# Identity made on the chip, maxima subtracted by GpSimd, style in the prologue

**Trace summary.** One profiled execution on the slowest core, in us unless ns is written; L12 is line 12 of the kernel. 1 busy time (PEld: TensorE's weight loads), 2 busy tenths in 40 slices (PEclk: granted clock), 3 DMA queues, 4 the chain that ended last, 5 costly groups with the idle time before them and its releaser, 6 DMA issues.

```text
span 69.6 us, 2081 instructions; the slowest of 8 cores (68.4 to 69.6 us)
## 1 busy us (share of the span) xinstructions
PE 64.2 (92%) x700; PEld 49.9 (72%) x700; DVE 49.7 (71%) x223; ACT 46.1 (66%) x142; POOL 38.5 (55%) x60
## 2 busy tenths in 40 slices
PE   3998999899999899699999999999999999999960
PEld 1334963775568855547896599889799999899950
DVE  5249588893999698559789978466689949508840
ACT  0606238837999979999991227899359899369100
POOL 6200007988999973069979997016835185613200
DMA  0889999999999999800000000000000000100001
GB/s 0 190 173 227 260 307 311 306 348 306 349 314 307 316 339 360 323 12 0 9 0 5 0 0 0 0 9 0 0 14 0 0 0 0 47 0 0 0 0 38
DMA packets 3081, 8.47 MB, mean 122 GB/s; under 512 B 480, under 2 KB 1456, under 8 KB 2816
## 3 DMA queue, kind: packets, MB, share of 16 engines
q1 hardware_dynamic: 2832, 8.02, 37.2%
q10 hardware_dynamic: 240, 0.34, 2.1%
HBM read 8.23 MB, written 0.13 MB: 120 GB/s over the span
## 4 chain that ended last, share of the span: by engine, by line
PE 62%; DVE 13%; ACT 11%; DMA 5%; issue 5%; ACTq 0%; DVEq 0%
PE bank L725 5%; PE bank L895 5%; DMA vec_sb<-in_vecs 5%; PE bank L897 5%; PE bank L896 5%; PE bank L865 5%; PE bank L864 5%; PE bank L866 5%; ACT probs L493 3%; DVE negs L1243 3%; PE bank L612 3%; PE bank L629 2%; DVE pT_low L1252 2%; ACT L422 2%; PE bank L891 2%
## 5 line engine op out<-in xcount | busy, mean ns | idle before, releaser
L533 ACT ACTIVATE hide<-bank,vec_sb 128x128 f32<-128x128 f32 x64 | 17.3, 398 | 5.1 <-PE bank L866 3.7
L372 POOL TENSOR_TENSOR hide_low<-hide 128x512 bf16<-128x512 f32 x8 | 9.3, 1162 | 10.4 <-ACT hide L533 10.4
L612 PE MATMUL bank<-idle 128*128 128x512 bf16 x34 | 11.3, 460 | 1.2 <-DVE idle L1027 1.2
L356 POOL TENSOR_TENSOR rstd<-mv,neghalf 128x1 f32<-128x1 f32 x8 | 4.8, 600 | 12.9 <-DVE mv L1200 12.8
L895 PE MATMUL bank<-w_sb,hide 128*128 128x128 bf16 x64 | 11.7, 219 | 0.0
L897 PE MATMUL bank<-w_sb,hide_low 128*128 128x128 bf16 x64 | 11.7, 219 | 0.0
L896 PE MATMUL bank<-w_low,hide 128*128 128x128 bf16 x64 | 11.6, 217 | 0.0
L865 PE MATMUL bank<-hT,w_low 128*128 128x128 bf16 x60 | 10.7, 218 | 0.0
L864 PE MATMUL bank<-hT,w_sb 128*128 128x128 bf16 x60 | 10.7, 218 | 0.0
L866 PE MATMUL bank<-hT_low,w_sb 128*128 128x128 bf16 x60 | 10.7, 217 | 0.0
L493 ACT ACTIVATE probs<-negs,negmax 128x128 f32<-128x128 f32 x32 | 10.1, 394 | 0.3 <-DVE negmax L1243 0.3
(11 more groups left out here) (207 smaller groups left out, 159.1 us busy)
## 6 DMA issues: line engine op xcount, KB each, us to landing
w_sb<-in_experts SPq DMA_DIRECT2D x8, 512.0 KB, 17.1
bias_sb<-in_bias SPq DMA_DIRECT2D x2, 1024.0 KB, 11.2
mat_sb<-in_mats SPq DMA_DIRECT2D x1, 516.0 KB, 16.2
mat_sb<-in_mats SPq DMA_DIRECT2D x1, 256.0 KB, 5.4
mat_sb<-in_mats ACTq DMA_DIRECT2D x1, 240.0 KB, 3.9
sml_sb<-in_smls SPq DMA_DIRECT2D x1, 203.1 KB, 6.5
mat_sb<-in_mats SPq DMA_DIRECT2D x1, 192.0 KB, 6.0
mat_sb<-in_mats SPq DMA_DIRECT2D x1, 160.0 KB, 6.3
```

Source lines behind the costliest of these rows:

```text
L372: pool.tensor_tensor(hide_low[:, slot, :], hide[:, slot, :], high(hide[:, slot, :]), ALU.subtract).then_inc(s_hl_pool, 1)
L533: ins = act.activation(hide[:, slot, col], up_bank(n)[:, col], ACT.Relu, bias=vec("exp_b1", e * FC + c, 1))
L612: pe.matmul(region, idle[:, 0:128], idle[:, 0:region.shape[-1]], start=True, stop=True)
```

**Starting point.**

| | before |
|---|---|
| median of 3 runs | 71.29 us (71.05 to 73.09) |
| the profiled execution | 71.38 us |
| its span, slowest core | 69.6 us (cores 68.4 to 69.6) |
| busy TensorE / VectorE / ScalarE / GpSimd | 92% / 71% / 66% / 55% |
| granted clock of TensorE, all cores | 1.00 |
| HBM read | 8.23 MB |

**Reference program.**

```python
h = rotate_pairs(x, theta, phi)                       # layer 0
z = h + up(expert[idx](gelu(h @ down.T + b)) + emb)   # layer 1: adapter
h = layernorm(z)
m = layernorm(h) * (1 + scale(t)) + shift(t)          # layer 2: t -> sin/cos -> silu -> W_ada
s = q @ k.T / sqrt(8) + bias; s[mask] = -1e30         # 16 heads of 8
h = m + softmax(s) @ v @ Wo + bo
h = h + gelu2(layernorm(h) @ W1 + b1) @ W2 + b2       # gelu2(x) = x * sigmoid(1.702 x)
n = instance_norm(layernorm(h))                       # layer 3
sty = mlp(subj_emb[subject_id])                       # relu, linear, relu, linear
r = n * (softplus(sty[:D]) + 1e-8) + sty[D:]
y = sum over top 2 of 8 experts: gate_e * (relu(r @ W1_e + b1_e) @ W2_e + b2_e)
out = h + y
```

**Patch.** Neither the identity nor the matrix of the pair rotation is loaded any more; GpSimd makes both from an iota. The columns `before` and `exp_b1` move from the first load to a late one. Zero products take a constant of zero in place of a tile that VectorE cleared. In steps 1, 2 and 3 of attention GpSimd subtracts the maxima, and ScalarE takes one exponential of 512 columns in place of four of 128. The style products have 128 columns (each of the two columns repeated 64 times) and come in the prologue, but for the last of them. The orders of all four engines change; the lists of TensorE, VectorE and GpSimd are cut here.

```diff
-WIDE = 1
+WIDE = 64
 VEC, NVEC = table(
...
-    ("freq", 1), ("sign", 1), ("iota_p", 1), ("e16", 4), ("down_b", 1),
+    ("freq", 1), ("sign", 1), ("other", 1), ("iota_p", 1), ("e16", 4), ("down_b", 1),
...
-    ("before", E * E), ("exp_b1", E * FC))
 MAT, NMAT = table(
-    ("adapt_w", 128), ("rep_a", A), ("down_w", A), ("down_swap", A), ("ident", 128), ("turned", 128),
+    ("rep_a", A), ("down_w", A), ("down_swap", A), ("adapt_w", 128),
...
+    ("before", E * E), ("exp_b1", E * FC))
 # gpsimd
             def identity():
-                pool.wait_ge(s_early, 16)
+                pool.iota(distance[:, :], [[1, 128]], base=0, channel_multiplier=-1).then_inc(p_distance, 1)
+                pool.wait_ge(p_distance, 1)
+                pool.tensor_scalar(ident, distance[:, :], 0.0, None, ALU.is_equal).then_inc(p_ident, 1)
+                pool.wait_ge(s_vec, 16)
+                pool.tensor_scalar(turned[:, :], distance[:, :], vec("other"), vec("sign"), ALU.is_equal, ALU.mult).then_inc(p_turned, 1)
+            def shifted(s):
+                b, g = divmod(s, GROUPS)
+                heads = slice(g * HG, (g + 1) * HG)
+                pool.wait_ge(s_max, s * 2 + 2)
+                pool.tensor_tensor(negs[:, b, heads, :], negs[:, b, heads, :], negmax[:, b, heads].unsqueeze(2).to_broadcast([128, HG, S]),
+                                   ALU.subtract).then_inc(s_shift, 1)
+            identity()
             constants()
+            masked()
             inverse_root(0, 0)
-            masked()
+            identity_short()
+            inverse_root(0, 1)
             inverse_root(1, 0)
...
+            weights1_low(0)
+            shifted(1)
+            shifted(2)
+            shifted(3)
             weights2_low(0)
 # scalar
+            def exps_whole(s):
+                b, g = divmod(s, GROUPS)
+                heads = slice(g * HG, (g + 1) * HG)
+                act.wait_ge(s_shift, up_to(s, SHIFTED))
+                act.activation(probs[:, b, heads, :].rearrange("p h s -> p (h s)"), negs[:, b, heads, :].rearrange("p h s -> p (h s)"),
+                               ACT.Exp, scale=-1.0).then_inc(s_exp, 2)
             time_silu()
+            subject_out()
+            style_first_out()
+            style_second_out()
             tables("natural_log_exp_and_others")
+            style_third_out()
             queries(0, 0)
-            subject_out()
             queries(0, 1)
+            style_values()
             queries(0, 2)
+            style_exp()
             queries(0, 3)
+            exps(0)
+            style_log()
             values(0)
-            style_first_out()
-            exps(0)
-            style_second_out()
-            exps(1)
             turned_high(0)
-            style_third_out()
-            exps(2)
+            exps_whole(1)
+            queries(1, 0)
+            exps_whole(2)
             turned_high(1)
-            style_values()
-            exps(3)
+            queries(1, 1)
+            exps_whole(3)
+            queries(1, 2)
             turned_high(2)
-            queries(1, 0)
             turned_high(3)
...
 # tensor
-            pe.wait_ge(p_idle, 1)
-            filler(P[3][:, :], 11)
+            filler(P[3][:, :], 9)
             adapter_chosen()
             adapter_bias()
-            filler(P[3][:, :], 1)
             adapter_down(0)
             adapter_up()
+            adapter_down(1)
             adapter_turn(0)
+            adapter_out(0)
+            subject()
+            adapter_turn(1)
+            adapter_out(1)
+            filler(P[3][:, :], 3)
+            embedding_products()
+            style_first()
+            masks(0)
+            masks(1)
+            style_second()
...
 # vector: stats, moments, centred, scaled, normed of the second sequence
 # now stand ahead of maxima(0); ff, route and gated sums moved by a place or two
```

More of the change, by code:

```diff
@@ L60 @@
     ("idx", 3 * NB), ("angle", 2 * NB), ("offset", 2 * NB), ("offset_turns", 2 * NB), ("half", NB), ("half_turns", NB),
-    ("freq", 1), ("sign", 1), ("iota_p", 1), ("e16", 4), ("down_b", 1),
+    ("freq", 1), ("sign", 1), ("other", 1), ("iota_p", 1), ("e16", 4), ("down_b", 1),
     ("b_scale", 1), ("b_shift", 1), ("bq", 1), ("bk", 1), ("g2", 1), ("beta2", 1), ("ln_g", 1), ("ln_b", 1),
-    ("hyp_b1", 1), ("hyp_b2", 1), ("sty_b1", 1), ("sty_g", 1), ("sty_b", 1), ("bv", 1), ("head4", HG),
+    ("hyp_b1", 1), ("hyp_b2", 1), ("sty_b1", 1), ("sty_g", 1), ("sty_b", 1), ("bv", 1), ("head4", HG))
+MAT, NMAT = table(
+    ("rep_a", A), ("down_w", A), ("down_swap", A), ("adapt_w", 128),
+    ("W_ada", 2 * D), ("gamma_rows", D), ("beta_rows", D), ("Wq", D), ("Wk", D), ("Wv", D),
+    ("Wo", D), ("sty_w1", SH // 2), ("hyp_w2", SH), ("W1", FF), ("W2", FF), ("router_w", E),
     ("before", E * E), ("exp_b1", E * FC))
-MAT, NMAT = table(
-    ("adapt_w", 128), ("rep_a", A), ("down_w", A), ("down_swap", A), ("ident", 128), ("turned", 128),
-    ("W_ada", 2 * D), ("gamma_rows", D), ("beta_rows", D), ("Wq", D), ("Wk", D), ("Wv", D),
-    ("Wo", D), ("sty_w1", SH // 2), ("hyp_w2", SH), ("W1", FF), ("W2", FF), ("router_w", E))
 ADA_AT, QKV_AT, STY_AT, LATE = MAT["W_ada"][0], MAT["Wq"][0], MAT["Wo"][0], MAT["W1"][0]
 SML, NSML = table(
-    ("expert_b", A), ("domain_emb", A), ("subj", SE), ("ident32", A), ("up_w", D), ("hyp_w1", SH),
+    ("expert_b", A), ("domain_emb", A), ("subj", SE), ("up_w", D), ("hyp_w1", SH),
     ("sty_w2", 2 * D), ("pick", ROWS), ("b1_rep", 128), ("rows_rep", D))
@@ L99, in sml @@
             return sml_sb[0:rows, SML[n][0] + j:SML[n][0] + j + (SML[n][1] if w is None else w)]
-        ident = mat("ident")
+        distance = sb("distance", [128, 128], I32)
+        ident_sb, turned = sb("ident_sb", [128, 128]), sb("turned", [128, 128])
+        ident = ident_sb[:, :]
         ident_bf = sb("ident_bf", [128, 128], BF16)
         maskneg = sb("maskneg", [128, T], BF16)
-        idle = sb("idle", [128, 512], BF16)
+        zero = nc.const_aps.tensor(0.0, (128, 1), F32).bitcast(BF16)[:, 0:1]
         idf = sb("idf", [128, 3 * NB])
@@ L234, in build @@
         s_w = [sem(f"s_w{e}") for e in range(E)]
-        p_idle, p_ones, p_zero, p_zero_t, p_sty0, p_vones, p_half, p_eps, p_bf, p_mask, p_pick = [
-            sem(n) for n in ("p_idle", "p_ones", "p_zero", "p_zero_t", "p_sty0", "p_vones", "p_half", "p_eps", "p_bf", "p_mask", "p_pick")]
+        p_ones, p_zero, p_zero_t, p_sty0, p_vones, p_half, p_eps, p_distance, p_ident, p_turned, p_bf, p_mask, p_pick = [
+            sem(n) for n in ("p_ones", "p_zero", "p_zero_t", "p_sty0", "p_vones", "p_half", "p_eps", "p_distance", "p_ident", "p_turned", "p_bf", "p_mask", "p_pick")]
         p_idf, p_a, p_t, p_idc, p_valid, p_oh4, p_hot_e, p_hots, p_invalid, p_hot_s, p_picked, p_passed = [
@@ L252, in build @@
         s_q, s_k, s_v, s_qT, s_kbd, s_vh, s_vl = [sem(n) for n in ("s_q", "s_k", "s_v", "s_qT", "s_kbd", "s_vh", "s_vl")]
-        s_score, s_max, s_exp, s_pt, s_hi, s_lo = [sem(n) for n in ("s_score", "s_max", "s_exp", "s_pt", "s_hi", "s_lo")]
+        s_score, s_max, s_shift, s_exp, s_pt, s_hi, s_lo = [sem(n) for n in ("s_score", "s_max", "s_shift", "s_exp", "s_pt", "s_hi", "s_lo")]
         s_cx, s_rsum, s_ctxv, s_tc, s_ctxT, s_z2 = [sem(n) for n in ("s_cx", "s_rsum", "s_ctxv", "s_tc", "s_ctxT", "s_z2")]
@@ L266, in build @@
         LOW_ON_DVE = (1, 3, 5, 7, 9, 11, 13, 15)
+        SHIFTED = (1, 2, 3)
         def up_to(n, mine):
@@ L372, in hidden_low @@
                 pool.tensor_tensor(hide_low[:, slot, :], hide[:, slot, :], high(hide[:, slot, :]), ALU.subtract).then_inc(s_hl_pool, 1)
+            identity()
             constants()
+            masked()
             inverse_root(0, 0)
-            masked()
+            identity_short()
+            inverse_root(0, 1)
             inverse_root(1, 0)
-            identity()
-            biases()
-            inverse_root(0, 1)
+            biases_loaded()
+            biases_split()
+            inverse_root(1, 1)
+            biases_placed()
+            weights1_low(0)
+            shifted(1)
+            shifted(2)
+            shifted(3)
             weights2_low(0)
-            weights1_low(0)
-            inverse_root(1, 1)
+            weights1_low(1)
             weights2_low(1)
-            weights1_low(1)
             weights1_low(2)
             weights2_low(2)
+            weights2_low(3)
+            inverse_root(2, 0)
             weights1_low(3)
+            weights1_low(4)
+            weights2_low(4)
             style_scales()
[L390 to L393, removed]
             weights2_low(5)
+            inverse_root(3, 0)
             weights1_low(5)
-            inverse_root(3, 0)
-            weights2_low(6)
             weights1_low(6)
             inverse_root(4, 0)
+            weights2_low(6)
             weights2_low(7)
+            inverse_root(2, 1)
             weights1_low(7)
-            inverse_root(2, 1)
             hidden_low(0)
@@ L527, in hidden @@
```

(190 more changed lines are left out.)

52 lines of the change are left out of this document (21 added, 31 removed).

**Effect.** The kernel now needs 1.6% less time.

Over runs interleaved with the kernel before, the changed kernel takes 0.984 of its time (95% interval 0.980 to 0.988), which is about 70.1 us against 71.2 us. The ratio leaves out the 16 of 20 executions in which at least one core took 69.2 to 69.9 us and rests on the other four, of 69.59 to 70.31 us. Over all 20 executions the medians are level: 71.24 us (69.59 to 71.85) against 71.22 us (70.88 to 73.09). There were 25 cores of 69.2 to 69.9 us, all with a recorded clock of 1.00.

A forecast was written before the change was run, and what follows sets the result against it. ScalarE was taken to set the pace from 16 to 37 us. Gains of 1.9, 0.8 and 0.4 us sum to 3.1; 1.2 taken back leaves 1.9, hence 69.4 us, range 67.9 to 71.3 us.

The forecast's parts named there:

- the case of no clear change: Whole kernel: a time within 2% of the kernel before, chance 0.35.
- The pace of ScalarE: Attention, 16 to 37 us: ScalarE sets the pace; steps 1 to 3 fall from about 1.2 to 0.55 us each, some 1.9 us.
- The hop through GpSimd: Attention steps 1 to 3: GpSimd subtracts at about 1.05 us, adding a hop of latency before each of three exponentials.
- Smaller first loads: Start of the kernel: vector table 72 to 24.5 KB, load beside it 240 to 112 KB, 0.4 us gained.
- Style in the prologue: Seven style instructions of ScalarE leave the attention stage for its waits in the prologue, 0.8 us gained.
- The sum of 1.9 us after what is given back: Whole kernel: 3.1 us off the path, 1.2 us taken back, leaving 1.9 us of gain, 69.4 us.
- hops and absorption: Costs within 1.2 us taken back: GpSimd's latency before three exponentials, and TensorE absorbing part of what ScalarE frees.
- strongest way to a loss: Prologue: style chain's five TensorE-ScalarE turns, hops about 0.4 us, delay queries and first scores over 2.5 us; about 71.8 us.

**Why the time came out at 0.984 and not at the 69.4 us forecast.**

The main cause of the measured outcome: the change takes 2.0 to 2.4 us off the cores whose TensorE runs at full clock (core 0: 66.6 instead of 69.0 us), about 1.5 us of it by the merged exponentials. It gives 1.1 to 2.7 us of that back on other cores, because with nine products of zeros at the start, instead of eleven, TensorE's clock does not come up, or does not stay up, on every core over the first adapter products. The metric takes the slowest core. In four of 20 executions that was a core at half clock for part of the prologue (0.984 of the time before); in the other 16 it was a core of 69.2 to 69.9 us, and over all 20 the median is level with the kernel before (71.24 against 71.22 us). With eleven products, and the rest of the change as it is, the kernel took 69.49 us, 0.975 of the kernel before. The kernel before with nine in place of eleven took 74.77 us, where it took 72.33 us beside it with eleven.

Both 70.1 us (0.984) and the median of 71.24 us lie in the forecast range of 67.9 to 71.3 us. But the forecast held a gain of over 2% the likeliest, at 0.56; what came is the case of no clear change, which it gave 0.35.

**The pace of ScalarE, forecast at 1.9 us for three merged exponentials: right, a little too high.** One instruction took 0.63 us (0.55 forecast) in place of 1.27. With the exponentials per head again and nothing else undone, the stretch from the first exponentials to the eighth and last high copy took 19.68 instead of 18.23 us, 1.45 us more, and a full-clock core took 68.2 instead of 66.6 us.

**The hop through GpSimd, forecast as a cost: not seen.** Each subtraction took 1.04 us as read beforehand, but ScalarE waited for none of the three, as the change puts other work of ScalarE in front of each. In the version with the style instructions back in the attention steps, where less of that work was in front, it waited 0.35 and 0.16 us for two of them.

**Smaller first loads, forecast at 0.4 us: borne out as far as it was measured.** Moving the table's columns alone, in the kernel before, gave 0.4 us. The smaller load on the other queue was not tried alone. In the changed kernel the table was read 1.1 us earlier on core 0, and the first exponentials started 0.75 us earlier there (0.4 us in the medians of the full-clock cores), although the prologue holds more work now.

**Style in the prologue, forecast at 0.8 us for seven instructions: not seen.** Seven times the forecast's own 0.15 us would be 1.05 us. Only three of the seven went to waits of ScalarE ahead of the first query scaling; the other four now lie between the queries and the first exponentials. And the attention stage did not get shorter by it: with the exponentials per head, but style moved out and all else as changed, the stretch from the first exponentials to the eighth high copy took 19.68 us, against 19.42 us before. The change moved one other instruction of ScalarE into that stretch (the first sequence's values, 0.28 us) and reordered the other engines, and no run isolates the style instructions.

**The sum of 1.9 us after what is given back: near for one kind of core, where 2.0 to 2.4 us were measured, but in part by luck.** On core 0 the terms came out as 0.75 us ahead of attention, 1.45 us by the merge, 0.26 us lost by the rest of the attention stage, and 0.45 us gained in the expert part. The forecast had the merge and style at 2.7 us, nothing for the expert part, and 1.2 us taken back for hops and absorption. Its errors nearly cancel. From the first hidden tile to the end the expert part took 27.8 instead of 28.3 us, and 27.9 with the exponentials per head, so its gain is not the merge's; what it comes from was not separated. TensorE may absorb some of what ScalarE frees: it is busy 13 of 13 us from 16 to 24 and 32 to 37 us, where it was busy 12.6 us before.

**The step that failed is a term that the forecast put at nothing: the products of zeros at the start.** It had TensorE at full clock beside ScalarE from 16 to 37 us, which came true (1.00 there after, too), and did not price the prologue's clock. The change cuts these products from eleven to nine and starts them 0.4 us earlier, as they no longer wait for VectorE to clear a tile. On four cores of the profiled execution the clock rose while they ran, and they ended 0.23 to 0.66 us before the adapter's first products could start. There the clock was then granted at half over part of the prologue. On one of them that was from 7.1 to 10.5 us, and its first query scaling came 0.9 us later than on a full-clock core that started the adapter at the same time. Where the clock has not risen by their end, TensorE can stay at its slow pace until about 12 us: with the exponentials per head, eight products took 1.94 us instead of 1.08 on such a core, and its span was 2.7 us longer. No trace of the changed kernel itself holds such a core; its cores of 69.3 us are put down to this because they are 2.7 us longer too, at a recorded clock of 1.00, and are gone with eleven products. The forecast's strongest way to a loss, hops of the style chain that hold back the queries, did not occur: on core 0 the first query scaling came 0.76 us earlier. What took the gain away was the clock.

The Trainium skill, in "TensorE: Matmul & The Clock Gate", section "What's actually happening", says that the array's clock is at half by default and is released by activity. The runs here agree: products of 512 columns started 0.42 us apart at first ((4.85 - 0.63) / 10 us for eleven, with 0.63 us for one) and 0.22 us apart once up ((2.54 - 0.38) / 10).

What is not settled is which feature of the prologue decides for a core. A gap ahead of the adapter is not enough: one core of the kernel before with nine waited 1.29 us there and took 69.5 us at full clock. Nor is a gap needed for a slow core: one with none in its rows stayed slow to 12 us. Two more products of zeros behind the adapter's first products left three of four executions at 71.49 us or more, where two more at the start left none above 69.61 us. Eleven at the start are no guarantee either: one of seven executions of the kernel before, beside its version with nine, took 74.67 us, with one core of 72.9 us at a recorded clock of 1.00.

**What to carry to other kernels.**

Products of zeros that hold TensorE's clock are part of the schedule: when a load lands earlier or the start moves, count them again, and read every core of several executions, since one of eight cores sets the time. An engine with spare time can take a small per-row operation out of many short instructions of a full one, if other work of the full engine lies in front of each hand-over. A reordering of two engines could not be undone by itself here (the kernel took 77.67 us), so test parts whose instructions keep their places.

**What the runs showed that was not expected.**

- A recorded clock of 1.00 is no proof of full clock at the start of a program. On a core that kept the slow pace until about 12 us the windows read 1.00 throughout, while three products of zeros took 1.49 us instead of 0.81. The Trainium skill, in "TensorE: Matmul & The Clock Gate", section "Seeing it yourself", warns that recorded clock events have been unreliable; these rows agree.
- The same kernel has cores of three kinds in one execution: with the exponentials per head, 68.1 to 68.2 us, 69.6 us at a mean clock of 0.975, and 70.9 us. The steps are 1.4 and 2.7 us.
- Two products of zeros fewer at the start cost the kernel before some 2.4 us in the median (74.77 against 72.33 us in that comparison), though each occupies TensorE for 0.22 to 0.42 us.
